# A state-space stage rewritten as one unrolled pipeline of state steps

## What was changed

Preparation and state steps become one block without hardware loops. Step m = 16 b + n runs through all 64 pairs of batch and state. After the work of a step each engine does a piece of the preparation of batch b+1 (`stage`) and of the finishing of batch b-1 (`finish`), chosen by n. The four taps of the convolution become four matmuls with diagonal matrices (`taps`). Both channel groups go through one product and one scan of 1,024 elements; the decay at each group's first token is set to zero so that the scan starts anew there. Absolute value and ReLU of dt move from VectorE to ScalarE, and a table with Exp and Ln is loaded by hand.

```diff
-        da = sb("da", [P, 4, N])
-        dbu = sb("dbu", [P, 4, N])
-        hs = sb("hs", [P, 4, N])
-        hc = sb("hc", [P, 4, N])
+        da = sb("da", [P, 3, CI, N])
+        dbu = sb("dbu", [P, 2, CI, N])
+        hs = sb("hs", [P, 3, CI, N])
+        hc = sb("hc", [P, 2, CI, N])
+        BC, CC, YC, SIDE = 0, 2, 4, 6
...
+                dve.memset(da[:, :, :, 0:1], 0.0)
...
+                for c in range(CI):
+                    for t in range(DC):
+                        dve.tensor_scalar(taps[:, c, t, :], k.ident[:, :], conv_w[:, c, t:t + 1], None, ALU.mult)
...
+                def convolve(b, c):
+                    wait("xz_evac", 4 * b + c + 3)
+                    for t in range(DC):
+                        last = pe.matmul(psum[:, SIDE + c, :], taps[:, c, t, :], xp[:, c, t:t + N], start=(t == 0), stop=(t == DC - 1))
+                    last.then_inc(s["cv_full"], 1)
...
+                def stage(b, n):                      # TensorE
+                    if n < 4:
+                        project_xz(b, n)
+                    if n in (4, 5):
+                        convolve(b, n - 4)
+                    if n == 7 and b >= 2:
+                        project_out(b - 2)
+                    if n == 9:
+                        project_xd(b)
+                    if n == 11:
+                        for c in range(CI):
+                            project_dt(b, c)
...
+                for n in range(DS):
+                    stage(0, n)
+                for m in range(B * DS):
+                    b, n = divmod(m, DS)
+                    if n == 0:
+                        wait("xd_copied", b + 1)
+                    wait("b_used", m - 1)
+                    pe.matmul(psum[:, BC + m % 2, :], sel[:, n, :], xd[:, b % 2, :], start=True, stop=True).then_inc(s["b_full"], 1)
+                    wait("c_copied", m - 1)
+                    wait("hc1_done", m - 1)
+                    pe.matmul(psum[:, CC + m % 2, :], sel[:, DS + n, :], xd[:, b % 2, :], start=True, stop=True).then_inc(s["c_full"], 1)
+                    if m >= 2:
+                        sums(m - 2)
+                    if b + 1 < B:
+                        stage(b + 1, n)
+                    elif n == 7:
+                        project_out(b - 1)
...
+                def stage(b, n):                      # ScalarE
+                    q = b % 2
+                    if n == 6:
+                        for c in range(CI):
+                            wait("u_done", b)
+                            wait("cv_full", 2 * b + c + 1)
+                            act.activation(conv[:, c, :], psum[:, SIDE + c, :], ACT.Silu, bias=conv_b[:, c:c + 1]).then_inc(s["cv_evac"], 1)
+                        wait("xz_evac", 4 * b + 4)
+                        act.activation(flat(zb[:, q, :, :]), flat(zb[:, q, :, :]), ACT.Silu).then_inc(s["z_silu"], 1)
+                        act.preload_act_table_set(EXP_LN)
+                    if n == 10:
+                        wait("dtr_done", b + 1)
+                        wait("c_full", DS * (b - 1))
+                        act.activation(xd[0:XD, q, :], psum[0:XD, SIDE + 1, :], ACT.Copy).then_inc(s["xd_copied"], 1)
+                    if n == 11:
...
+                for m in range(B * DS):
+                    b, n = divmod(m, DS)
+                    wait("scanned", m - 2)
+                    if n == 0:
+                        wait("dt_done", b + 1)
+                    for c in range(CI):
+                        last = act.activation(da[:, m % 3, c, 1:N], dt[:, b % 2, c, 1:N], ACT.Exp, scale=neg_a[:, c, n:n + 1])
+                    last.then_inc(s["da_done"], 1)
+                    wait("c_full", m + 1)
+                    wait("hc0_done", m - 1)
+                    act.activation(c_sb[:, m % 2, :], psum[:, CC + m % 2, :], ACT.Copy).then_inc(s["c_copied"], 1)
+                    if b + 1 < B:
+                        stage(b + 1, n)
...
+                for m in range(B * DS):               # VectorE
+                    b, n = divmod(m, DS)
+                    if n == 0:
+                        wait("dtu_done", b + 1)
+                    wait("b_full", m + 1)
+                    row = psum[:, BC + m % 2, :].unsqueeze(1).to_broadcast([P, CI, N])
+                    dve.tensor_tensor(dbu[:, m % 2, :, :], dtu[:, b % 2, :, :], row, ALU.mult).then_inc(s["b_used"], 1)
+                    if m:
+                        weighted(m - 1)
+                    wait("b_used", m + 1)
+                    wait("da_done", m + 1)
+                    wait("hc0_done", m - 2)
+                    dve.tensor_tensor_scan(flat(hs[:, m % 3, :, :]), flat(da[:, m % 3, :, :]), flat(dbu[:, m % 2, :, :]), 0.0,
+                                           ALU.mult, ALU.add).then_inc(s["scanned"], 1)
+                    if b:
+                        finish(b - 1, n)
+                    if b + 1 < B:
+                        stage(b + 1, n)
```

More of the change, by code:

```diff
@@ L1002, in mamba_phase @@
         load = names(ctx, "mw", nc, "loaded", "turned", "copied", "done")
[L1003 to L1005 removed]
+        s = names(ctx, "mb", nc, "zeroed", "sel", "xz_full", "xz_evac", "cv_full", "cv_evac", "z_silu", "u_done", "xd_full", "dtr_done", "xd_copied",
+                  "dt_full", "dt_abs", "dt_max", "dt_exp", "dt_ln", "dt_added", "dt_done", "dtu_done", "b_full", "c_full", "b_used", "c_copied",
+                  "da_done", "scanned", "hc0_done", "hc1_done", "y_full", "y_evac", "y_step", "yg_done", "out_full", "out_done")
         def sb(name, shape, dt=F32):
@@ L1014, in mamba_phase @@
         conv_w = sb("conv_w", [P, CI, DC])
+        taps = sb("taps", [P, CI, DC, P])
         conv_b = sb("conv_b", [P, CI])
@@ L1025, in mamba_phase, with flat @@
         xp = sb("xp", [P, CI, DC - 1 + N])
[L1026 to L1029, removed]
+        zb = sb("zb", [P, 2, CI, N])
+        u = sb("u", [P, 2, CI, N])
+        dt = sb("dt", [P, 2, CI, N])
+        dtu = sb("dtu", [P, 2, CI, N])
+        xd = sb("xd", [P, 2, N])
         conv = sb("conv", [P, CI, N])
         dtr = sb("dtr", [DR, N])
+        soft = sb("soft", [P, CI, N])
         tmp = sb("tmp", [P, CI, N])
-        dtu = sb("dtu", [P, CI, N])
+        yg = sb("yg", [P, CI, N])
         c_sb = sb("c_sb", [P, 2, N])
-        da = sb("da", [P, 4, N])
-        dbu = sb("dbu", [P, 4, N])
-        hs = sb("hs", [P, 4, N])
-        hc = sb("hc", [P, 4, N])
-        yg = sb("yg", [P, CI, N])
+        da = sb("da", [P, 3, CI, N])
[3 more added lines that the diff above has]
+        BC, CC, YC, SIDE = 0, 2, 4, 6
+        def flat(x):
+            return x.rearrange("p c t -> p (c t)")
         with nc.Block() as block:
@@ L1069, in _ @@
             def _(dve):
+                dve.memset(da[:, :, :, 0:1], 0.0)
+                dve.wait_ge(load["loaded"], 1 + 16 * 9)
+                dve.tensor_scalar(neg_a[:, :, :], neg_a[:, :, :], 80.0, None, ALU.min).then_inc(load["copied"], 1)
+                for c in range(CI):
+                    for t in range(DC):
+                        dve.tensor_scalar(taps[:, c, t, :], k.ident[:, :], conv_w[:, c, t:t + 1], None, ALU.mult)
                 dve.wait_ge(load["turned"], 1 + 2)
@@ L1100, in _, with wait @@
             def _(pe):
[L1101 to L1105, removed]
-                    for c in range(CI):
-                        last = pe.matmul(psum[0:XD, 4, :], w_xT[:, c, :], batch(u, c, b), start=(c == 0), stop=(c == CI - 1))
-                    last.then_inc(s["xd_full"], 1)
-                    pe.wait_ge(s["xd_evac"], 1 + b + 1)
-                    for c in range(CI):
-                        pe.matmul(psum[:, 5 + c, :], w_dtT[:, c * P:(c + 1) * P], dtr[:, :], start=True, stop=True).then_inc(s["dt_full"], 1)
+                def wait(sem, count):
+                    if count > 0:
+                        pe.wait_ge(s[sem], 1 + count)
@@ new lines, in project_xz @@
+                def project_xz(b, c):
+                    if c < 2:
+                        wait("dt_max", 2 * (b - 1) + c + 1)
+                    else:
+                        wait("xz_evac", 4 * b + c - 1)
+                    pe.matmul(psum[:, SIDE + c % 2, :], w_inT[:, c * P:(c + 1) * P], k.XA[:, b, PAD:ROW], start=True, stop=True).then_inc(s["xz_full"], 1)
+                def convolve(b, c):
[3 more added lines that the diff above has]
+                    last.then_inc(s["cv_full"], 1)
@@ new lines, in project_out @@
+                def project_out(b):
+                    if b + 2 < B:
+                        wait("cv_evac", 2 * (b + 2) + 1)
+                    else:
+                        wait("dt_max", 2 * (B - 1) + 1)
+                        wait("out_done", b)
+                    wait("yg_done", b + 1)
+                    for c in range(CI):
+                        last = pe.matmul(psum[:, SIDE, :], w_outT[:, c, :], yg[:, c, :], start=(c == 0), stop=(c == CI - 1))
+                    last.then_inc(s["out_full"], 1)
@@ new lines, in project_xd, with project_dt @@
```

(225 more changed lines are left out.)

6 lines of the change are left out of this document (removed).

## The program it belongs to

```python
xz = _bound(jnp.einsum('bld,ed->ble', hidden_states, W_in))     # _bound clips to 0..1
x, z = jnp.split(xz, 2, axis=-1)
xc = depthwise_causal_conv(x, conv_w) + conv_b                  # 4 taps
x = _bound(jax.nn.silu(xc))
x_dbl = jnp.einsum('bld,ed->ble', x, W_x)                       # 8 + 16 + 16 columns
dt = _bound(x_dbl[..., :8]); Bm = x_dbl[..., 8:24]; Cm = x_dbl[..., 24:]
dt = jnp.clip(jax.nn.softplus(jnp.einsum('blr,dr->bld', dt, W_dt) + b_dt), 0.0001, 20.0)
A = jnp.exp(A_log)
def step(h, inp):                                               # over the 512 tokens
    u_t, dt_t, B_t, C_t = inp
    h = jnp.exp(-dt_t[..., None] * A) * h + (dt_t * u_t)[..., None] * B_t[:, None, :]
    return h, jnp.einsum('bdn,bn->bd', h, C_t)
y = _bound(ys + x * D)
y = _bound(y * jax.nn.silu(z))
out = jnp.einsum('bld,ed->ble', y, W_out)
```

## Baseline

| what | value |
|---|---|
| time, median of 3 runs | 5451.67 us (5448.25 to 5453.95) |
| the profiled execution's own time | 5438.05 us |
| its span in the profile | 5436.3 us |
| busy over the span: PE, DVE, ACT, POOL | 87%, 76%, 62%, 50% |
| first projection of the block starts | 48.75 us |
| preparation ends (last clamp of dt) | 149.52 us |
| last output of the block added to X | 487.55 us |

### Profiler output for the unedited kernel

The page is one execution under the profiler, slowest core; times in us unless marked ns, Lnnn a source line. Parts: engine busy times, 40 slices in busy tenths (PEclk is TensorE's granted clock), DMA queues, the critical chain, the costliest instruction groups (busy, mean ns, idle before and its releaser), DMA issues. The chain is left out here.

```text
span 5436.3 us, 135547 instructions
## 1 busy us (share of the span) xinstructions
PE 4737.4 (87%) x51446; PEld 3032.6 (56%) x51638; DVE 4133.6 (76%) x8982; ACT 3352.3 (62%) x7201; POOL 2735.3 (50%) x3646
## 2 busy tenths in 40 slices
PE   4775899999999999777777778658999999999997
PEld 2232566666666666434444344335666666666665
DVE  5897677777777777479898999966777777777774
ACT  2432677777777777444545444435777777777775
POOL 1221666666666666223233333316666666666663
PEclk7898999999999999988888889869999999999999
DMA  0000222222222222100000000002222223222221
GB/s 18 0 0 12 75 71 71 68 69 69 78 62 74 67 76 63 27 15 2 2 2 2 1 2 2 2 1 79 67 73 65 77 62 79 65 74 67 76 63 40
DMA packets 162491, 247.18 MB, mean 45 GB/s; under 512 B 36228, under 2 KB 56640, under 8 KB 161734
## 3 DMA queue, kind: packets, MB, share of 16 engines
q1 hardware_dynamic: 161862, 238.65, 16.9%
HBM read 36.15 MB, written 1.05 MB: 7 GB/s over the span
## 5 line engine op out<-in xcount | busy, mean ns | idle before, releaser
L940 POOL TENSOR_TENSOR f_rope<-f_rope,f_t 128x1024 f32<-128x1024 f32 x384 | 905.7, 2359 | 524.2 <-DVE f_t L854 524.2
L953 POOL TENSOR_TENSOR f_rope<-f_rope,f_rn 128x1024 f32<-128x1024 f32 x384 | 730.6, 1903 | 56.7 <-POOL f_rn L932 2.6
L490 PE MATMUL psum<-f_wqkv,f_xs 128*128 128x512 f32 x1536 | 729.6, 598 | 22.6 <-DVE f_t L854 22.6
L859 DVE TENSOR_REDUCE f_ss<-f_sq 128x16 f32<-128x1024 f32 x384 | 459.9, 1198 | 335.9 <-ACT f_sq L721 333.0
L1827 POOL TENSOR_SCALAR tk_scores<-tk_scores,tk_m 128x408 f32<-128x408 f32 (+28 forms) x232 | 239.2, 1031 | 783.2 <-DVE tk_m L1787 619.3
L684 ACT ACTIVATE f_kT<-psum 64x512 f32<-64x512 f32 (+1 forms) x960 | 485.3, 525 | 83.4 <-PE psum L481 73.8
L721 ACT ACTIVATE f_sq<-psum 128x1024 f32<-128x1024 f32 x384 | 393.3, 1024 | 218.7 <-PE psum L490 218.3
L854 DVE TENSOR_TENSOR f_t<-psum,f_rot 128x1024 f32<-128x1024 f32 x384 | 466.0, 1213 | 0.0
L850 DVE TENSOR_TENSOR f_rope<-psum,f_rot 128x1024 f32<-128x1024 f32 x384 | 465.3, 1212 | 0.0
L876 DVE TENSOR_REDUCE f_den<-f_prob 128x16 f32<-128x1024 f32 x192 | 234.2, 1220 | 296.0 <-ACT f_prob L726 296.0
L490 PEld LDWEIGHTS psum<-f_wqkv,f_xs 128*128 128x128 f32 x1536 | 279.3, 192 | 305.9 <-issue 298.7
(11 more groups left out here) (240 smaller groups left out, 9759.7 us busy)
## 6 DMA issues: line engine op xcount, KB each, us to landing
f_v<-f_v_tok SPq DMA_DIRECT2D x1152, 128.0 KB, 2.4
f_v<-f_v_tok SPq DMA_DIRECT2D x768, 64.0 KB, 2.0
f_wqkv<-in_Wqkv SPq DMA_DIRECT2D x36, 512.0 KB, 4.0
f_wo<-in_Wo SPq DMA_DIRECT2D x12, 512.0 KB, 4.0
f_w<-in_W SPq DMA_DIRECT2D x12, 341.0 KB, 3.3
f_w<-in_W SPq DMA_DIRECT2D x24, 64.0 KB
tk_wkv<-in_Wkv SPq DMA_DIRECT2D x1, 1024.0 KB
out<-y_tok SPq DMA_DIRECT2D x4, 256.0 KB, 2.5
```

Source lines behind the costliest of these rows:

```text
L490: last = pe.matmul(psum[:, n, :], xs[:, j % 2, :], wqkv[:, INNER * which + 512 * n:INNER * which + 512 * (n + 1)], start=True, stop=True)
L859: dve.tensor_reduce(ss[:, H * half:H * (half + 1)], sq[:, half, :, :], AX_X, ALU.add).then_inc(s[f"{name}_ss"], 1)
L940: pool.tensor_tensor(part, part, t2[:, half, :, :], ALU.add).then_inc(s[f"{name}_added"], 1)
L953: pool.tensor_tensor(part, part, rn[:, H * half:H * (half + 1)].unsqueeze(2).to_broadcast([P, H, DH]), ALU.mult).then_inc(s[f"{name}_norme ...
```

## Forecast, written ahead of the run

VectorE was taken to set the pace in the state steps; the terms sum to 345 us for the stage, 94 us less than 439, giving 5358 us, 8 times in 10 between 5340 and 5388.

## Timing with the edit

New time over old: 0.9823, so faster.

| what | before | after |
|---|---|---|
| time, median | 5451.05 us (4 runs) | 5354.91 us (4 runs, 5349.07 to 5358.87) |
| ratio to before | | 0.9823, 95% interval 0.9806 to 0.9840 |
| the profiled execution's own time, span | 5438.05, 5436.3 us | 5358.87, 5357.1 us |
| busy over the span: PE, DVE, ACT, POOL | 87%, 76%, 62%, 50% | 89%, 76%, 62%, 51% |
| first projection of the block to its last output add | 48.75 to 487.55: 438.8 us | 49.92 to 393.23: 343.3 us |

The medians are 96.1 us apart, and the state-space block is 95.5 us shorter. The two profiled spans differ by 79.2 us only: everything behind the block took 4948.8 us in the one profile and 4963.9 us in the other. 13 us of that difference lie in the attention block that keeps 64 keys (1358 us at a granted clock of 0.86, 1371 us at 0.84), whose code is unchanged.

The account below looks back on a forecast made before the run.

Parts of the forecast that it names:

- exposed first preparation: First batch's preparation, ahead of the state steps: it stays exposed, about 31 us.
- 64 steps: State steps on VectorE: scan about 2.25 us, wide product about 1.2, remaining product 0.6; 4.0 us each, 256 us.
- VectorE's other work between the steps: Preparation of three batches (some 7.5 us of VectorE each, without convolution) and finishing of three (4.5 us) move between steps: 36 us.
- held-up steps: State steps delayed by the convolution's two steps on TensorE and ScalarE's table loads: 4 us a batch, 12 us.
- last finish: Finishing of the last batch, behind the state steps: it costs 10 us.
- feared other side: State-space stage: queue waits lower TensorE's clock to 0.62; stage 560 us, time 5575 us; chance of slower 0.03.

## Afterwards

### Why the forecast of 5358 us held, and which of its terms were off

The main cause of the 96 us is that three of four preparations and three of four finishes no longer stand alone. With both taken out from between the state steps, and everything else as in the new kernel, the block takes 397.8 us in place of 343.3 us, and the kernel loses 54.5 us by the ratios of the times. The other 41 us of the block's 95.5 come mostly from the shorter step: 4.41 to 3.91 us, 64 times, is 32 us. The remaining 9 us were not run separately. By the traces some 2 us of them lie in the preparation (106.9 us for four batches with the passage to the first step in the old kernel, 105.3 us in the new one with the preparation set apart), the others in the finishes and in the start of each batch's steps.

The forecast was a sum over VectorE's queue: one preparation and one finish that still stand alone, the steps, the work that moves in between them, and the time in which a step waits for another engine. Term by term, against the trace of the new kernel:

| term | forecast | measured |
|---|---|---|
| exposed first preparation | 31 us | 26.1 us |
| 64 steps | 256 us (4.0 each) | 250.2 us (3.91 each) |
| VectorE's other work between the steps | 36 us | 36.6 us (what the others leave of the block) |
| held-up steps | 12 us | 17.5 us |
| last finish | 10 us | 12.9 us |
| sum | 345 us | 343.3 us |

- The step: the mechanism was right. The forecast said that the scan would be free of GpSimd's product, which would fall beside VectorE's two products. It does: the product ends 0.27 us before the next scan starts, and 64 scans of 1,024 elements take 2.28 us each (forecast 2.25). The step is 0.09 us shorter than forecast, as the product starts 2.20 us after the scan and the next product 1.11 us after that, both before the one ahead has ended. With two instructions of 512 elements in place of each wide one, in the new order, a step takes 4.03 us; with the old order as well it takes 4.27 us, and the second scan again meets GpSimd's product. So the width of the instructions is worth 0.12 us a step, and most of the gain is the order and GpSimd's place in it.
- That the two engines hold each other up is seen in the kernel before: a scan that started while GpSimd's product still had 0.97 us to run took 2.05 us, another that met its last 0.40 us took 1.48 us, and one that met nothing 1.22 us. The Trainium skill, SBUF — State Buffer, section "Who interferes with whom", says that a VectorE instruction with both inputs in SBUF contends with a GpSimd instruction that reads SBUF, and that the order of issue decides which of them is blocked. The trace agrees: the scans started second, and the added 0.83 and 0.26 us are the remaining time of GpSimd's product less about 0.14 us.
- Held-up steps: mis-sized, 12 us forecast (4 a batch) and 17.5 measured: 4.7 us each for two batches and 8.1 us for the first, which has no finishing work among its steps. The places were the forecast ones: VectorE waits 10.8 us for TensorE's spreading of B behind the convolution's matmuls, and 6.7 us for ScalarE's decay behind the Silu and its two table loads. With the convolution on VectorE both together shrink to 1.3 us. For the first wait that shows the cause, since TensorE then has no such block. For the second it does not: ScalarE's stretch lies at the same time there, and VectorE is busy with the convolution while it lasts. How much of the 6.7 us is the late convolution and how much the table loads stays open.
- Exposed preparation: mis-sized, 31 us forecast and 26.1 measured to the first step's product. In the old kernel the first batch takes 28.9 us from its first projection to its last clamp, at a granted clock of 0.61; in the new one 24.8 us, at 0.91. The clock is most of that difference: the two projections behind the convolution are links of the chain. At a granted clock of 1.00 they take 1.88 and 1.98 us, at 0.50 they took 3.63 and 3.78, and what waits for them starts 2.7 us sooner. The convolution's matmuls keep TensorE at work ahead of them. With the convolution on VectorE, TensorE is idle for 7.88 us there, the first of the two takes 3.61 us again, at 0.50, and the preparation takes 27.0 us. Most of the rest of the 4.1 us lies in the chain behind the projections, where ScalarE now loads no table between Exp and Ln.
- The last finish took 2.9 us more than forecast. The single terms were off by up to 5.8 us and cancelled to within 2 us; that the total came so close is in part luck.
- The feared other side, TensorE at a lower clock among the waits and a time of 5575 us (its own terms give about 5573), did not come: the granted clock is 0.94 to 0.98 through the steps.

### What to carry to other kernels

A serial chain of small operations that crosses engines can be worth hiding between the rounds of a loop that one engine paces: here 37 us of exposed chain a batch became some 18 us of work and waits on the pacing engine. Its price is read off that engine's queue: the work that comes onto it, and what an inserted block holds up on the queues that feed it. Moving work to an engine that feeds the pacing one gains little where its block delays the feed: with the convolution moved to TensorE, 19.5 us of work left VectorE's queue between the steps, 16 us of waits came back, and the block is 3.3 us shorter than with the convolution on VectorE.

### What the runs showed of the hardware

VectorE and GpSimd hold each other up also between the steps, where the forecast had not looked. The timeline of the kernel after, where the step size of batch 1 is finished among the steps of batch 0:

```profile
142.58 1.20 DVE L1265 TENSOR_TENSOR mb_dt<-mb_dt,mb_soft 128x1024 f32<-128x1024 f32 x1
142.75 2.17 POOL L1331 TENSOR_TENSOR mb_hc<-mb_hs,mb_c_sb 128x512 f32<-128x512 f32 x1 [2.63 <-DVE mb_hs L1314]
143.81 1.65 DVE L1267 TENSOR_SCALAR mb_dt<-mb_dt 128x1024 f32<-128x1024 f32 x1
```

GpSimd's product, 1.28 us beside VectorE's products with PSUM, takes 2.17 us here: it started behind an addition of two SBUF tiles and ended 1.14 us after that. The clamp that follows, SBUF to SBUF, took 0.69 us in the first preparation, where GpSimd is idle, and 1.65 us here. So whichever started first delayed the other by nearly its whole remaining time. In the kernel before the same is seen on a scan:

```profile
324.75 1.27 POOL L1273 TENSOR_TENSOR mb_hc<-mb_hs,mb_c_sb 128x512 f32<-128x512 f32 x1 [15.43 <-ACT mb_c_sb L1215]
325.05 2.05 DVE L1247 TENSOR_TENSOR_SCAN mb_hs<-mb_da,mb_dbu 128x512 f32<-128x512 f32 x1
```

A scan's cost runs with its length, and hardly with the number of instructions: 1.22 us for 512 elements, 2.28 us for 1,024, and two of 512 back to back 2.33 us.
